# Attention with softmax sums folded two by two by accumulating DMAs, and three buffers for the split keys and queries

## The edit

- `pair_sum` has two parts (even p) and `quad_sum` two parts for each of two blocks (odd p). After parts 1 and 3 GpSimd issues a DMA that adds `pair_sum` onto `quad_sum` (1 MB each), in all blocks but the last, whose sums run reads all four tiles.
- The sums run once per block, 8 matmuls, in part 3 of the following block. One evacuation, one hop, one reciprocal per block; the addition on VectorE is gone, and the results are used a block later.
- `kq` has three buffers; its DMAs for pair n+2 are issued in pair n.
- ScalarE scales `raw` in place and evacuates the output product into `oT`, which GpSimd normalises in place.
- In the sync engine's order the hop of the sums comes first in a block, and its loop is written out.

```diff
-        kq = [m.sb(f"kq{p}", [QK_ROWS, 2, 4, S], F16) for p in range(2)]
-        raw, scaled = m.sb("raw", [P, 2, S]), m.sb("scaled", [P, 2, S])
+        kq = [m.sb(f"kq{p}", [QK_ROWS, 2, 4, S], F16) for p in range(3)]
+        raw = m.sb("raw", [P, 2, S])
...
-        pair_sum = m.sb("pair_sum", [P, 4, 4, CH])
+        pair_sum, quad_sum = m.sb("pair_sum", [P, 2, 4, CH]), m.sb("quad_sum", [P, 2, 2, 4, CH])
...
-                if p % 2 == 1 and n == 1 and blk * 4 + p < BLOCKS * 4 + 2:
-                    place[blk, "sums", p // 2] = len(by_dve)
+                if (p, n) == (3, 1) and blk > 0:
+                    place[blk, "sums"] = len(by_dve)
                     by_dve.append(by_dve[-1])
...
+            for blk in range(BLOCKS):
+                n = blk // 2
+                if blk >= 2:
+                    spread_sums(blk)
+                if blk % 2 == 1 and n + 2 < PAIRS:
+                    load_parts(n + 2)
+                if blk >= 2:
                     store_recips(blk)
                     load_recips(blk)
...
+                if blk % 2 == 1 and n + 3 < PAIRS:
+                    load_raw(n + 3)
+                if blk % 2 == 0 and 0 < n and n + 1 < PAIRS:
+                    wait_apart(sync, s_pv, blk * 4 + 2)
+                    load_v(n + 1)
+                if blk + 1 < BLOCKS:
+                    load_max_rows(blk + 1, place[blk, "maxima"])
+                if blk % 2 == 1 and n > 0:
+                    store_oT(n - 1, blk + 2)
...
+            for blk in range(BLOCKS):
+                for p in range(4):
+                    for j in (0, 2):
+                        if j == 0 and p % 2 == 0 and blk > 0:
+                            pool.wait_ge(s_quad[p // 2], blk * 16)
+                        if j == 0 and p % 2 == 1 and blk > 1:
+                            pool.wait_ge(s_sum, blk - 1)
+                        pool.wait_ge(s_exp, blk * 16 + (p * 4 + j + 4))
+                        out = pair_sum[:, p // 2] if p % 2 == 0 else quad_sum[:, blk % 2, p // 2]
+                        pool.tensor_tensor(out[:, j:j + 2, :], probT[:, p % 2, j:j + 2, 0, :], probT[:, p % 2, j:j + 2, 1, :],
+                                           ALU.add).then_inc(s_pre, 2)
+                        if blk % 2 == 0 and blk // 2 + 2 < PAIRS and (p, j) in ((2, 0), (3, 2)):
+                            low_part(blk // 2 + 2, 0 if p == 2 else 1)
+                    if p % 2 == 1 and blk + 1 < BLOCKS:
+                        pool.wait_ge(s_pre, blk * 16 + (p * 4 + 12))
+                        pool.dma_start(quad_sum[:, blk % 2, p // 2], pair_sum[:, p // 2], accum_op=ALU.add).then_inc(s_quad[p // 2], 16)
+                    if p == 2 and blk >= 2:
+                        normalise(blk)
...
-                            if p % 2 == 1 and j == 0:
-                                sums(blk, p // 2, blk * 16 + 8 * (p // 2) + 8)
...
+                        if p == 3 and j == 0 and blk > 0:
+                            for o in range(2):
+                                pe.wait_ge(s_quad[o], blk * 16)
+                            sums(blk, [quad_sum[:, (blk - 1) % 2, o] for o in range(2)])
```

More of the change, by code:

```diff
@@ L670, in attend @@
         probT = m.sb("probT", [P, 2, 4, 2, CH])
-        pair_sum = m.sb("pair_sum", [P, 4, 4, CH])
+        pair_sum, quad_sum = m.sb("pair_sum", [P, 2, 4, CH]), m.sb("quad_sum", [P, 2, 2, 4, CH])
         oT = m.sb("oT", [P, 2, S])
-        pv_out, sum_out = ([m.sb(f"{name}{o}", [P, CH]) for o in range(2)] for name in ("pv_out", "sum_out"))
-        some_sums, all_sums = m.sb("some_sums", [P, 2, 16]), m.sb("all_sums", [P, 16])
-        some_recips, recip = m.sb("some_recips", [P, 16]), m.sb("recip", [P, CH])
+        sum_out = m.sb("sum_out", [P, CH])
+        some_sums, some_recips, recip = m.sb("some_sums", [P, 16]), m.sb("some_recips", [P, 16]), m.sb("recip", [P, CH])
         half_max, negmax = m.sb("half_max", [P, 2, 16, 2]), m.sb("negmax", [P, 16])
@@ L693, in attend @@
         s_exp = m.sem("exp")
-        s_pre = m.sem("pair_sum")
+        s_pre, s_quad = m.sem("pair_sum"), m.sems("quad_sum", 2)
         s_pv, s_sum = m.sem("pv"), m.sem("sums")
@@ L697, in attend @@
         s_raw, s_sums_out = m.sem("pv_evacuated"), m.sem("sums_evacuated")
-        s_sd, s_ss = m.sems("sums_stored", 2), m.sem("sums_spread")
-        s_added, s_rec = m.sem("sums_added"), m.sem("reciprocal")
+        s_sd, s_ss = m.sem("sums_stored"), m.sem("sums_spread")
+        s_rec = m.sem("reciprocal")
         s_rd, s_rb = m.sem("recips_stored"), m.sem("recips_in")
@@ L714, in attend @@
                     by_dve.append(by_dve[-1] + 1)
-                if p % 2 == 1 and n == 1 and blk * 4 + p < BLOCKS * 4 + 2:
-                    place[blk, "sums", p // 2] = len(by_dve)
+                if (p, n) == (3, 1) and blk > 0:
+                    place[blk, "sums"] = len(by_dve)
                     by_dve.append(by_dve[-1])
-        sums_at = {u: key[0] * 2 + key[2] + 1 for key, u in place.items() if key[1] == "sums"}
+        sums_at = {u: key[0] for key, u in place.items() if key[1] == "sums"}
         def wait_apart(eng, sem, count):
@@ L728, in _, with load_raw, load_parts @@
                 sync.dma_start(dst[:, :], src).then_inc(s_const, 16)
-            def load_raw(n, b, g):
-                wait_apart(sync, s_split, n * 4 + 4)
+            def load_raw(n):
+                b, g = n // G, n % G
+                if n > 0:
+                    wait_apart(sync, s_lo, n * 2)
                 for o, src in enumerate((kT_s, qT_s)):
-                    sync.dma_start(raw[:, o:o + 1, :], src[bass.ds(b * P, P), bass.ds(g, 1), :]).then_inc(s_in, 16)
-            def load_parts(n, par):
-                wait_apart(sync, s_lo, n * 2 + 4)
+                    sync.dma_start(raw[:, o:o + 1, :], src[b * P:(b + 1) * P, g:g + 1, :]).then_inc(s_in, 16)
+            def load_parts(n):
+                par = n % 3
+                wait_apart(sync, s_lo, n * 2 + 2)
+                if n >= 3:
+                    wait_apart(sync, s_st, (n - 2) * 32)
                 for r, (k_part, q_part) in enumerate(((0, 2), (1, 2), (0, 3))):
@@ L740, in load_parts, with load_v @@
                                        hi_lo[j * HD:(j + 1) * HD, k_part:q_part + 1:q_part - k_part, :]).then_inc(s_qk[par], 16)
-            def load_v(par, b, g):
-                sync.dma_start(v[par][:, :, :], v_s[bass.ds(b * P, P), :, bass.ds(g * P, P)]).then_inc(s_v[par], 16)
+            def load_v(n):
+                b, g = n // G, n % G
+                sync.dma_start(v[n % 2][:, :, :], v_s[b * P:(b + 1) * P, :, g * P:(g + 1) * P]).then_inc(s_v[n % 2], 16)
             def spread_sums(blk):
[L747 to L757, removed]
+                wait_apart(sync, s_sums_out, blk - 1)
+                sync.dma_start(sums_s, sum_out[0:P:HD, :]).then_inc(s_sd, 16)
+                wait_apart(sync, s_sd, (blk - 1) * 16)
+                sync.dma_start(some_sums[:, :], sums_s.rearrange("j (a c) -> (j a) c", c=16)).then_inc(s_ss, 16)
@@ L759, in store_recips, with load_max_rows @@
             def store_recips(blk):
-                wait_apart(sync, s_rec, blk + 1)
-                wait_apart(sync, s_out, blk + 2)
+                wait_apart(sync, s_rec, blk - 1)
+                wait_apart(sync, s_out, blk + 1)
                 sync.dma_start(recip_s.rearrange("j (a c) -> (j a) c", c=16), some_recips[:, :]).then_inc(s_rd, 16)
             def load_recips(blk):
-                wait_apart(sync, s_rd, blk * 16 + 16)
+                wait_apart(sync, s_rd, (blk - 1) * 16)
                 sync.dma_start(recip[:, :], recip_s.unsqueeze(1).broadcast_to([4, HD, CH])).then_inc(s_rb, 16)
-            def load_max_rows(batch, done, par, half):
-                wait_apart(sync, s_red, done)
+            def load_max_rows(blk, u):
+                wait_apart(sync, s_red, by_dve[u])
@@ L779, in _ @@
[L779 to L802, removed]
-                    spread_sums(blk)
[L804 to L811, removed]
+                wait_apart(sync, s_md, blk * 16 + 16)
@@ new lines, in load_max_rows, with store_oT @@
+                sync.dma_start(kq[blk // 2 % 3][QK:QK + 2, 1, :, blk % 2 * CH:(blk % 2 + 1) * CH],
+                               rows_s.rearrange("r (j c) -> r j c", c=CH)).then_inc(s_mr, 16)
+            def store_oT(n, done):
+                b, g = n // G, n % G
+                wait_apart(sync, s_out, done)
+                sync.dma_start(oT_s[b * P:(b + 1) * P, g:g + 1, :], oT[:, n % 2:n % 2 + 1, :]).then_inc(s_o[n % 2], 16)
+            for n in range(2):
+                load_raw(n)
+                if n == 0:
+                    load_v(0)
+                    load_v(1)
+                    for buf in kq:
+                        sync.dma_start(buf[QK + 2:QK_ROWS, 1, :, :], step_q).then_inc(s_fill, 16)
+                        sync.dma_start(buf[QK:QK_ROWS, 0, :, :], step_k).then_inc(s_fill, 16)
+                load_parts(n)
@@ L812, in turn @@
+            load_raw(2)
```

(177 more changed lines are left out.)

54 lines of the change are left out of this document (9 added, 45 removed).

## What the kernel has to compute

```python
logits = einsum('bhqd,bhkd->bhqk', qh, kh) / sqrt(32)
logits = logits + log(tril(ones(S, S)) * 1e-09 + 1e-09)
attn = softmax(logits, axis=-1)
out = einsum('bhqk,bhkd->bhqd', attn, vh)
```

## Where the time went without the edit

| | |
|---|---|
| time, median of 3 | 3634.07 us (3630.43 to 3640.87) |
| the profiled execution | 3636.28 us, span 3634.5 us |
| mean granted TensorE clock | 0.975 |
| TensorE matmul busy | 3416.4 us, 94% |
| VectorE busy | 2542.5 us, 70% |
| ScalarE busy | 2150.0 us, 59% |
| GpSimd busy | 1657.3 us, 46% |
| DMA | 495.42 MB, mean 136 GB/s |

### Its profile

One profiled execution on the slowest core, in us unless ns is written; L12 is line 12 of the kernel. 1 busy time (PEld: TensorE's weight loads), 2 busy tenths in 40 slices (PEclk: granted clock), 3 DMA queues, 4 the chain that ended last, 5 costly groups with the idle time before them and its releaser, 6 DMA issues. The chain is left out here.

```text
span 3634.5 us, 55525 instructions
## 1 busy us (share of the span) xinstructions
PE 3416.4 (94%) x19242; PEld 1385.1 (38%) x19242; DVE 2542.5 (70%) x4050; ACT 2150.0 (59%) x2525; POOL 1657.3 (46%) x810
## 2 busy tenths in 40 slices
PE   6999996999999999999999999978869999899999
PEld 3444442333333333333333333324434444344444
DVE  7777774777777777777777777736854444477775
ACT  3444442676776776666767667655645555466664
POOL 0000001687877878778778788766641111100000
PEclk9999997999999999999999999998989999999999
DMA  5445444123323223232232332317864445566653
GB/s 195 162 167 179 162 154 126 52 61 87 81 69 89 68 78 92 59 88 78 73 87 66 81 92 61 87 33 279 302 219 185 185 185 200 205 257 236 244 212 115
DMA packets 218568, 495.42 MB, mean 136 GB/s; under 512 B 46320, under 2 KB 80240, under 8 KB 191608
## 3 DMA queue, kind: packets, MB, share of 16 engines
q1 hardware_dynamic: 205340, 442.82, 37.0%
q10 hardware_dynamic: 13056, 50.33, 3.4%
HBM read 256.08 MB, written 186.67 MB: 122 GB/s over the span
## 5 line engine op out<-in xcount | busy, mean ns | idle before, releaser
L908 DVE TENSOR_REDUCE p_half_max<-p_scores 128x1 f32<-128x512 f32 x2048 | 1283.3, 683 | 390.3 <-PE p_scores L1034 375.3
L874 POOL TENSOR_TENSOR p_pair_sum<-p_probT 128x1024 f32<-128x1024 f32 x512 | 1206.1, 2361 | 400.9 <-ACT p_probT L1000 400.9
L1000 ACT ACTIVATE p_probT<-p_scoresT 128x1024 f32<-128x1024 f32 x1024 | 1011.5, 1022 | 376.9 <-PE p_scoresT L1053 242.8
L1034 PE MATMUL p_scores<-p_kq 96*128 96x512 f16 x2048 | 705.8, 388 | 62.2 <-DMA p_kq<-p_hi_lo 54.2
L1053 PE MATMUL p_scoresT<-p_kq 106*128 106x512 f16 x2048 | 644.2, 381 | 5.5 <-ACT p_probT L1000 5.3
L1062 PE MATMUL p_acc<-p_probT,p_v 128*32 128x512 f32 x4112 | 507.7, 600 | 0.0
L1034 PEld LDWEIGHTS p_scores<-p_kq 96*128 96x128 f16 x2048 | 191.0, 97 | 643.6 <-DVE p_half_max L908 357.6
L1473 PE MATMUL p_acc<-p_hi,all_win 128*128 128x512 f16 x1024 | 389.7, 381 | 12.2 <-POOL p_lo L1378 12.2
L1473 PE MATMUL p_acc<-p_lo,all_win 128*128 128x512 f16 x1024 | 389.6, 380 | 0.0
L1424 DVE TENSOR_REDUCE p_high<-p_g 128x1 f32<-128x2048 f32 x64 | 146.3, 2286 | 246.6 <-ACT p_g L1455 246.6
L1455 ACT ACTIVATE p_g<-p_acc,p_b_in,p_alpha 128x512 f32<-128x512 f32 x256 | 193.7, 776 | 174.1 <-PE p_acc L1473 174.0
(11 more groups left out here) (187 smaller groups left out, 4339.3 us busy)
## 6 DMA issues: line engine op xcount, KB each, us to landing
h_s<-p_g SPq DMA_DIRECT2D x64, 1024.0 KB, 3.9
p_h<-h_s SPq DMA_DIRECT2D x64, 1024.0 KB, 8.2
p_kq<-p_hi_lo SPq DMA_DIRECT2D x384, 128.0 KB, 2.4
p_x<-x SPq DMA_DIRECT2D x33, 1024.0 KB, 8.6
p_oT<-oT_s SPq DMA_DIRECT2D x36, 512.0 KB, 4.4
p_raw<-xnT_s SPq DMA_DIRECT2D x17, 1024.0 KB, 6.8
p_raw<-kT_s SPq DMA_DIRECT2D x33, 512.0 KB, 4.6
p_raw<-qT_s SPq DMA_DIRECT2D x33, 512.0 KB, 5.6
```

What stands on the lines that cost most here:

```text
L874: pool.tensor_tensor(pair_sum[:, p, j:j + 2, :], probT[:, p % 2, j:j + 2, 0, :], probT[:, p % 2, j:j + 2, 1, :], ALU.add).then_inc(s_pre, 2)
L908: dve.tensor_reduce(half_max[:, par, j * 4 + n // 2, n % 2:n % 2 + 1], scores[:, u % 3, :], axis=AX.X, op=ALU.max, negate=True).then_inc(s ...
L1000: act.activation(probT[:, p % 2, j, :, :], scoresT[:, j % 2, :, :], ACT.Exp).then_inc(s_exp, 1)
L1034: pe.matmul(scores[:, u % 3, :], kq[par][0:QK, 1, j, (t % 2 * 4 + qt) * P:(t % 2 * 4 + qt + 1) * P], kq[par][0:QK, 0, j, half * CH:(half + ...
```

## On the chip

Slower: a run takes 7.1% more time than it did.

The changed kernel takes 3894.05 us (median of 4, 3890.58 to 3895.0), the kernel before 3634.48 us in the same runs: ratio 1.0711, 95% interval 1.0692 to 1.0729. It is 260 us slower. The profiled execution of the changed kernel has a span of 3888.8 us and a mean granted clock of 0.926, against 0.975.

A forecast was written before the change was run, and what follows sets the result against it. TensorE was taken as the bound, 27.9 us per block; less 1.9 and 0.8, plus 0.9 given back, 26.1 us. The gain of 1.8 us x 64 = 115 us, 105 taken, gave 3530 us, range 3465 to 3625.

The forecast's parts named there:

- the sums run: Attention stage, TensorE: removing one of two runs of sums matmuls per block gives back 1.9 us per block.
- the waits for the parts: TensorE's idle time until the parts' transfers land: a third buffer should end it, 54.2 us in all, 0.8 us per block.
- some lost clock back: TensorE matmuls behind a wait for parts, 0.61 us where 0.39 is usual, should partly speed up; no total given.
- TensorE alone: TensorE's time per block in the attention stage after both savings: 27.9 - 1.9 - 0.8 = 25.2 us.
- allowance for GpSimd: 0.9 us per block given back because GpSimd is longer in every second block, making 26.1 us.
- GpSimd's added work: Two accumulating DMAs per block, 1 to 1.5 us of issuing each, bringing GpSimd from 22.1 to 24.6 us per block.
- the new limit in every second block: GpSimd outlasts TensorE where a block carries both low parts of a pair, 2.13 us each, through two probT buffers.
- strongest case for slower: GpSimd issues cost 3 us, or late accumulations make it wait for pair_sum: about 29.5 us per block, about 3735 us.

## Review

### Why the prediction was wrong

The forecast was 3530 us, 105 us faster; the kernel became 260 us slower, 3894 us. The main cause: the accumulating DMAs that GpSimd issues after the last part of an even block and after the second part of an odd one run at the same time as the 12 DMAs which rearrange the keys and queries, and as the hops of the reciprocals and the row maxima that the sync engine issues behind them. TensorE stands still 10.4 us per pair of blocks until the row maxima are there. With only these accumulations left in the kernel it took 3888 us; with only the other two, 3508 us.

**What is saved: right for the sums, too high for the rest.** The forecast gave 1.9 us per block for the sums run and 0.8 us for the waits for the parts, 173 us in 64 blocks, and expected some lost clock back. With the accumulations left out (the softmax sums then lack half of their tiles) and all else of the change in place, the kernel took 3500.8 us, 132 us under the kernel before. The sums' matmuls fell from 248.2 to 125.4 us, 1.9 us per block, as forecast. 371 reductions of 32 to a block in 300 us make 25.9 us per block, where 27.9 was read before; the forecast had 25.2 us for TensorE alone and 26.1 us with its allowance for GpSimd. The waits for the parts fell from 54.2 to 22.2 us, and in the kernel without accumulations all that is left of them (22.1 us) is one single wait. That makes 0.5 us per block, not 0.8: of the 54.2 us, 19.4 were one wait ahead of the blocks, which a third buffer cannot end. No clock came back: the mean granted clock was 0.973 there, 0.975 before.

**GpSimd's added work: sized about right, but it bound nothing.** The forecast made this the only price: 1 to 1.5 us per issue, and GpSimd as the new limit in every second block. An issue takes 0.89 us (111.8 us for 126), and the additions grew from 2.36 to 2.46 and 2.52 us. The two kernels with half the accumulations have the same load of it and differ by 380 us, so it is not the cause, and at 3508 us one of them shows that half of it costs about 7 us, less than the 9 us by which the kernel before differed between the two sets of runs.

**The step that failed: what the megabytes do to other transfers.** The forecast asked only when an accumulation lands for those who wait for it, and its strongest case for slower was GpSimd waiting for its `pair_sum` buffer, 3735 us. That never happened: a megabyte lands in 8.5 us, and GpSimd's idle time before these additions is ended by ScalarE (199.8 of 200.1 us). What was missing is a term for the neighbours: what the accumulations do to the other transfers stood at nothing, without a reason. The DMA share of the stage rose from about 0.3 to about 0.6; a 128 KB transfer of the parts takes 6.6 us to land in place of 2.4 (medians of the whole kernel), and in the pair of blocks looked at the 12 issues of the parts take 14.7 us in place of 7.8, and the store of the reciprocals 6.5 us in place of 1.9. In the sync engine's order these follow one another, with the maxima's hop last, so the delays add: 11.5 us, against a stall of 11.6 us. In the new order the maxima's hop also stands behind the raw loads, where it takes 6.8 us in place of 1.6 even without accumulations; by itself that cost nothing, but it left no time to spare.

**The sum.** Against the kernel without accumulations, the changed one has 315 us more of waits for the rows of the maxima (323.8 against 8.3) and 73 us more of TensorE's busy time for the same work (3375.3 against 3302.0 us), nearly all of it in the score matmuls (743.5 + 682.5 against 713.4 + 642.3), where the granted clock is lower: 0.88 of full speed in stretches with two stalls, and a 512-column matmul right behind a stall takes 0.58 us where 0.38 us is usual. Together 389 of the 390 us between their profiled spans. GpSimd's 331.2 us of waits for the reciprocals lie in the same stalls and are not added; but they hold ScalarE up nearly as long, so a quicker hop of the maxima alone would not give all of it back. The forecast counted on clock coming back with the old stalls; new and longer stalls took more away.

**The order of the sync engine is not the cause by itself.** Without the traffic the same order left 8.3 us of waits. With the traffic, moving the hops ahead of the parts made it 3949 us: the waits for the rows went, and ScalarE waited 448 us for the raw load, which then came last. Adding two accumulations per block to the kernel before, in the old order, cost 412 us, of which 129 us were waits for the parts, 138 us waits for VectorE, whose addition of two halves of the sums (gone in the changed kernel) had become slow beside GpSimd's additions, and 143 us more busy time at a lower clock. The length of the row of issues matters, though: with 4 of the 12 DMAs the kernel took 3762 us.

The Trainium skill, "DMA: Bandwidth & Descriptors", section "Issuing engines are not separate DMA queues" and the section "SWDGE vs HWDGE vs iDMA" around it, say that DMAs from GpSimd and from the sync engine go to different queues but run interleaved on the same 16 DMA engines, which take turns between the queues. The trace agrees in so far as a second queue did not keep the traffics apart: 2.4 us became 6.6 us.

Left open: whether a plain copy of the same megabytes would do the same harm, or part of it is due to the addition in the DMA; this was not tried. Nor was it tried whether the hops come on time if another engine issues the parts, or if they stand ahead of the raw loads only.

### What to carry to other kernels

Before you move work from a busy engine into large DMAs, list what else is in flight at the moment they will be issued, and above all the chains of small hops that an engine waits for; price the megabyte by what it delays, since its own reader may have all the slack it needs. The time of issue decides: the same 63 MB cost 7 us at one place, which is within the scatter between sets of runs, and 387 us at another. When one queue's order carries several hops, their delays add up to whoever stands last; the one reordering tried here only moved the stall to another engine.

### What was not expected of the hardware

- An accumulating DMA of 1024 KB, on-chip memory to on-chip memory, lands 8.5 us after its issue (median of 126), and costs GpSimd 0.89 us to issue.
- A DMA issue can block the issuing engine for long: 12 issues of 128 KB take 7.8 us in the median of 30 pairs without accumulations, 14.3 us in the changed kernel and 13.8 us (at most 17.6) in the kernel with only the accumulations beside them.
- An 8 KB store can take 11.6 us from its issue to the point at which the next hop goes out, when raw loads of 1 MB and an accumulation are under way; behind the raw loads alone it takes 6.8 us in the median, and 1.6 us in the kernel before, where it does not stand behind them.
- GpSimd's additions of 128x1024 elements take 2.36 us in the kernel before and 2.52 us (tile `pair_sum`) in the changed one, beside its own DMAs.
- An addition of 128x16 elements on VectorE, 0.17 us at its shortest, took 6.0 us when three long operations of GpSimd ran one after the other beside it, and ended with the last of them.
